# Second normalised rows of an AdaLN block: split into fp16 halves in row layout, each half turned by a transposing DMA, in a new order of work

**Profile.** The page is one execution under the profiler, slowest core; times in us unless marked ns, Lnnn a source line. Parts: engine busy times, 40 slices in busy tenths (PEclk is TensorE's granted clock), DMA queues, the critical chain, the costliest instruction groups (busy, mean ns, idle before and its releaser), DMA issues.

```text
span 1225.4 us, 30004 instructions
## 1 busy us (share of the span) xinstructions
PE 1140.8 (93%) x9878; PEld 887.2 (72%) x9878; DVE 1095.3 (89%) x2936; ACT 1029.3 (84%) x1786; POOL 1014.6 (83%) x924
## 2 busy tenths in 40 slices
PE   7565999999999999999999999999999988999996
PEld 5353787787877878788787787887877855656664
DVE  7989898999999999999999999999999668999973
ACT  4766999999999999999999999999998896777763
POOL 4786978888898898988988889888898799999762
PEclk8587999999999999999999999999999998999998
DMA  8362464564654645546456564554654300110000
GB/s 301 121 187 85 151 190 158 172 203 143 182 166 146 210 142 175 176 152 198 149 164 203 160 193 156 162 189 139 191 168 144 122 18 18 52 35 36 18 18 35
DMA packets 117528, 172.39 MB, mean 141 GB/s; under 512 B 12576, under 2 KB 94848, under 8 KB 117376
## 3 DMA queue, kind: packets, MB, share of 16 engines
q1 hardware_dynamic: 117376, 170.48, 43.6%
HBM read 90.73 MB, written 79.69 MB: 139 GB/s over the span
## 4 chain that ended last, share of the span: by engine, by line
PE 39%; issue 26%; POOL 22%; DVE 6%; ACT 4%; DMA 2%; SPq 1%; POOLq 0%; DVEq 0%; ACTq 0%
POOL hidden L1648 13%; POOL arena L1628 4%; PE mlp L632 3%; PE pair_mlp L606 3%; PE pair_mlp L506 3%; PE pair_mlp L485 3%; PE pair L497 2%; PE ring_pair L548 2%; PE pair L526 2%; PE ring_pair L550 2%; PE ring_pair L549 2%; DMA norm_raw<-n_away 2%; PE pair_mlp L600 2%; PE pair_mlp L563 1%; PE pair_mlp L565 1%
## 5 line engine op out<-in xcount | busy, mean ns | idle before, releaser
L1648 POOL TENSOR_TENSOR hidden<-hidden 128x2048 f16<-128x2048 f32 x96 | 392.4, 4088 | 3.1 <-ACT hidden L791 3.1
L782 ACT ACTIVATE hidden<-ring_pair,hidden_bias 128x512 f32<-128x512 f32 x384 | 253.5, 681 | 26.0 <-PE ring_pair L550 18.6
L994 DVE BATCH_NORM_STATS2 bn<-x_all 128x6 f32<-128x128 f32 x896 | 183.1, 275 | 3.0 <-POOL x_all L1607 1.3
L791 ACT ACTIVATE hidden<-hidden 128x2048 f16<-128x2048 f32 x96 | 183.0, 1906 | 1.9 <-DVE halves L1244 0.4
L1581 POOL TENSOR_TENSOR rstd<-ve,minus_half 128x8 f32<-128x8 f32 x104 | 170.6, 1640 | 0.0
L752 ACT ACTIVATE arena<-x_all,nmr,rstd 128x128 f32<-128x128 f32 x384 | 157.5, 482 | 12.8 <-issue 11.7
L548 PE MATMUL ring_pair<-arena,halves 128*128 128x512 f16 x384 | 146.4, 381 | 14.8 <-DVE halves L1244 10.1
L550 PE MATMUL ring_pair<-arena,halves 128*128 128x512 f16 x384 | 146.3, 381 | 0.0
L549 PE MATMUL ring_pair<-arena,halves 128*128 128x512 f16 x384 | 146.3, 381 | 0.0
L563 PE MATMUL pair_mlp<-halves,hidden 128*128 128x128 f16 x768 | 134.8, 220 | 1.9 <-issue 1.9
L564 PE MATMUL pair_mlp<-halves,hidden 128*128 128x128 f16 x768 | 134.8, 220 | 0.0
(11 more groups left out here) (193 smaller groups left out, 3209.2 us busy)
## 6 DMA issues: line engine op xcount, KB each, us to landing
n_away<-n_blocks SPq DMA_DIRECT2D x48, 512.0 KB, 2.9
norm_raw<-n_away SPq DMA_DIRECT2D x192, 128.0 KB, 3.9
k_away<-k_blocks SPq DMA_DIRECT2D x48, 512.0 KB, 4.5
arena<-k_away SPq DMA_DIRECT2D x192, 128.0 KB, 2.9
q_away<-q_blocks SPq DMA_DIRECT2D x48, 512.0 KB, 2.6
arena<-q_away SPq DMA_DIRECT2D x192, 128.0 KB, 3.5
x_all<-in_L_attn_x SPq DMA_DIRECT2D x8, 512.0 KB, 5.5
x_in<-in_L_attn_x SPq DMA_DIRECT2D x8, 512.0 KB, 4.3
```

Of the source, the lines that this page charges most:

```text
L782: act.activation(hidden_t[:, c * W + h * HALF:c * W + (h + 1) * HALF], ring[n % 2], ACT.Prelu, bias=hidden_bias[:, b:b + 1], scale=HIDDEN_ ...
L791: act.activation(half_rows(hidden_hi, h), half_rows(hidden_t, h), ACT.Copy).then_inc(hidden_hi_ready, 1)
L994: last = nc.vector.bn_stats(bn[:, 6 * t:6 * t + 6], src(t))
L1648: pool.tensor_tensor(half_rows(hidden_lo, h), half_rows(hidden_t, h), half_rows(hidden_hi, h), ALU.subtract).then_inc(hidden_lo_ready, 1)
```

**Old kernel.**

| | before |
|---|---|
| time, median of 3 | 1230.63 us (1229.89 to 1230.95) |
| profiled execution: its time / its span | 1227.13 us / 1225.4 us |
| TensorE (PE) busy over the span | 1140.8 us, 93% |
| VectorE (DVE) busy | 1095.3 us, 89% |
| ScalarE (ACT) busy | 1029.3 us, 84% |
| GpSimd (POOL) busy | 1014.6 us, 83% |
| share of the 16 DMA engines' span on the kernel's DMA queue | 43.6% |
| mean granted TensorE clock | 0.972 of full speed |

**Task.**

```python
for i in range(DEPTH):                      # 6 layers, 8 batch rows: 48 items
    xn = _layernorm(x, ln1_w[i], ln1_b[i])
    q, k, v = heads(xn @ wq[i]), heads(xn @ wk[i]), heads(xn @ wv[i])
    attn = _linear_attn(q, k, v)            # softmax of q over features, of k over tokens
    x = attn @ wo[i] + bo[i] + x
    xn = _layernorm(x, ln2_w[i], ln2_b[i])  # the "second normalised rows"
    hdn = xn @ w1[i]                        # 128 -> 512
    hdn = jnp.where(hdn >= 0, hdn, 0.01 * hdn)
    x = hdn @ w2[i] + x                     # 512 -> 128
```

**Modification.** The transpositions on TensorE are gone. The rows are now scaled by 2^7 as they are normalised (through the root that GpSimd computes). ScalarE rounds the normalised rows to fp16 within SBUF (`rows_hi`), VectorE subtracts that from the fp32 rows within SBUF (`rows_lo`), and SyncE issues one transposing DMA for each half, from SBUF to SBUF (128x1024 fp16), into `norm2_hi` and `norm2_lo`. Both DMAs still wait until the first MLP of the item before is done with these buffers. `ring_pair` is used by the first MLP alone. Room in SBUF for `rows_split` comes from placing several small buffers inside larger ones. The lists of steps of all engines are put in another order; on ScalarE and GpSimd the second normalisation stands one phase earlier. On TensorE `product_k` stands ahead of the first piece of the first MLP.

```diff
@@ buffers
-        q_blocks, k_blocks, n_blocks = (sb(n, W)[:, :] for n in ("q_blocks", "k_blocks", "n_blocks"))
+        all_blocks = sb("all_blocks", 3 * W)
+        q_blocks, n_blocks, k_blocks = (all_blocks[:, n * W:(n + 1) * W] for n in range(3))
+        rows_split = sb("rows_split", W)
+        rows_hi, rows_lo = (rows_split[:, n * HALF:(n + 1) * HALF].bitcast(F16) for n in range(2))
...
@@ SyncE
+            def turn_hi(i):
+                sp.wait_ge(rows_hi_ready, i + 1)
+                after(sp, hidden_done, PIECES * i)
+                sp.dma_start(norm2_hi.rearrange("p (t k) -> p t k", t=T), rows_hi, transpose=True).then_inc(norm2_hi_ready, 16)
+
+            def turn_lo(i):
+                sp.wait_ge(rows_lo_ready, i + 1)
+                after(sp, hidden_done, PIECES * i)
+                sp.dma_start(norm2_lo.rearrange("p (t k) -> p t k", t=T), rows_lo, transpose=True).then_inc(norm2_lo_ready, 16)
...
             def items(v):
-                if on(v - 1): fetch_n(v - 1)
+                if on(v - 4): turn_hi(v - 4)
+                if on(v - 4): turn_lo(v - 4)
+                if on(v - 2): send_k(v - 2)
                 if on(v - 2): fetch_k(v - 2)
                 if on(v - 2): send_q(v - 2)
                 if on(v): send_n(v)
                 if on(v - 2): fetch_q(v - 2)
-                if on(v - 1): send_k(v - 1)
+                if on(v): fetch_n(v)
...
@@ TensorE
-            def turn_norm2(i):
-                pe.wait_ge(norm2_ready, i + 1)
-                if i == 0:
-                    pe.wait_ge(bo_ready, 1)
-                else:
-                    pe.wait_ge(hidden_copied, PIECES * i)
-                for t in range(T):
-                    last = nc.tensor.transpose(tile(ring_pair, t), tile(norm2, t), identity[:, :])
-                last.then_inc(t2_done, 1)
-
             def first_mlp(i, n):
...
                 pe.wait_ge(weights_ready, DEPTH)
-                pe.wait_ge(norm2_lo_ready, i + 1)
-                if n > 1:
-                    pe.wait_ge(hidden_copied, PIECES * i + n - 1)
+                pe.wait_ge(norm2_hi_ready, 16 * (i + 1))
+                pe.wait_ge(norm2_lo_ready, 16 * (i + 1))
+                after(pe, hidden_copied, PIECES * i + n - 1)
...
+                if on(v - 2): context(v - 2)
                 if on(v - 5): second_mlp(v - 5, 7)
                 if on(v - 4): first_mlp(v - 4, 6)
-                if on(v - 2): context(v - 2)
+                if on(v - 2): context_out(v - 2)
                 if on(v - 4): first_mlp(v - 4, 7)
+                if on(v - 4): second_mlp(v - 4, 0)
-                if on(v - 2): context_out(v - 2)
-                if on(v - 4): second_mlp(v - 4, 0)
                 if on(v - 4): second_mlp(v - 4, 1)
-                if on(v - 3): turn_norm2(v - 3)
                 if on(v - 2): attend(v - 2)
                 if on(v - 4): second_mlp(v - 4, 2)
+                if on(v): product_k(v)
+                if on(v - 3): first_mlp(v - 3, 0)
+                if on(v - 3): first_mlp(v - 3, 1)
                 if on(v - 4): second_mlp(v - 4, 3)
-                if on(v - 3): first_mlp(v - 3, 0)
-                if on(v - 3): first_mlp(v - 3, 1)
-                if on(v): product_k(v)
...
@@ ScalarE
             def second_norm_high(i):
 
-                act.wait_ge(t2_done, i + 1)
-                after(act, hidden_done, PIECES * i)
-                after(act, norm2_lo_ready, i)
-                act.activation(norm2_hi, ring_pair[:, :], ACT.Copy, scale=ROW_SIZE).then_inc(norm2_hi_ready, 1)
+                act.wait_ge(norm2_ready, i + 1)
+                after(act, norm2_hi_ready, 16 * i)
+                after(act, rows_lo_ready, i)
+                act.activation(rows_hi, norm2, ACT.Copy).then_inc(rows_hi_ready, 1)
...
-                if on(v - 4): normalise2(v - 4, 0)
-                if on(v - 4): normalise2(v - 4, 1)
-                if on(v - 4): second_norm_high(v - 4)
+                if on(v - 3): normalise2(v - 3, 0)
+                if on(v - 3): normalise2(v - 3, 1)
+                if on(v - 3): second_norm_high(v - 3)
...
@@ VectorE
             def second_norm_low(i):
-                dve.wait_ge(norm2_hi_ready, i + 1)
-                after(dve, hidden_done, PIECES * i)
-                nc.vector.scalar_tensor_tensor(out=norm2_lo, in0=ring_pair[:, :], scalar=ROW_SIZE, in1=norm2_hi,
-                                               op0=ALU.mult, op1=ALU.subtract).then_inc(norm2_lo_ready, 1)
+                dve.wait_ge(rows_hi_ready, i + 1)
+                after(dve, norm2_lo_ready, 16 * i)
+                nc.vector.tensor_tensor(rows_lo, norm2, rows_hi, ALU.subtract).then_inc(rows_lo_ready, 1)
...
@@ GpSimd
-                pool.tensor_tensor(ve2[:, :], mv[:, :, 1], eps_cols[:, :], ALU.add).then_inc(ve2_ready, 1)
+                pool.tensor_scalar(ve2[:, :], mv[:, :, 1], LN_EPS, ROW_SIZE ** -2, ALU.add, ALU.mult).then_inc(ve2_ready, 1)
...
-                if on(v - 4): root2(v - 4)
+                if on(v - 3): root2(v - 3)
```

More of the change, by code:

```diff
@@ L61, in adaln_block @@
     UNITS = 2 * B
+    POOL_TILES = 4
     IDENTITY_STEP, MASK_STEP = 6, 8
@@ L88, in adaln_block @@
         row_bounds = sb("row_bounds", 1, KINDS)
-        down_rows = sb("down_rows", 2 * P, KINDS)
+        down_rows = x_in[0:KINDS, W + HALF:W + HALF + 2 * P]
         downs = sb("downs", KINDS)
@@ L93, in adaln_block @@
         bo_rows = sb("bo_rows", DEPTH * D)
-        ln_rows = sb("ln_rows", D, 4 * DEPTH)
+        ln_rows = x_in[0:4 * DEPTH, 2 * W - D:2 * W]
         ln_cols = sb("ln_cols", 4 * DEPTH)
@@ L150, in adaln_block @@
         HD = D // 2
-        f_wt = sb("f_wt", 2 * INNER + IC * D + HD)
+        f_wt = all_blocks[:, W:W + 2 * INNER + IC * D + HD]
         f_down_gated = layer_w[:, 0:2 * IC * D + HD]
-        f_x_scale, f_x_recip, f_x_inv = ([sb(f"{n}_{k}", TH * XB) for k in range(2)] for n in ("f_x_scale", "f_x_recip", "f_x_inv"))
-        f_h_scale, f_h_recip, f_h_inv = ([sb(f"{n}_{k}", TH * IB) for k in range(2)] for n in ("f_h_scale", "f_h_recip", "f_h_inv"))
+        FA = 3 * DEPTH * HID // 2
+        f_x_scale, f_x_recip, f_x_inv = ([halves[:, FA + (2 * n + k) * TH * XB:FA + (2 * n + k + 1) * TH * XB] for k in range(2)]
+                                         for n in range(3))
+        FB = FA + 6 * TH * XB
+        f_h_scale, f_h_recip, f_h_inv = ([halves[:, FB + (2 * n + k) * TH * IB:FB + (2 * n + k + 1) * TH * IB] for k in range(2)]
+                                         for n in range(3))
         f_mv, f_ve, f_shift, f_rstd, f_nmr = ([sb(f"{n}_{k}", TH * w) for k in range(2)] for n, w in (
             ("f_mv", 2), ("f_ve", 1), ("f_shift", 1), ("f_rstd", 1), ("f_nmr", 1)))
-        f_w_max, f_w_scale, f_w_inv = (sb(n, WCOLS // FP4_BLOCK) for n in ("f_w_max", "f_w_scale", "f_w_inv"))
+        f_w_max, f_w_scale, f_w_inv = (x_in[:, WCOLS + n * WCOLS // FP4_BLOCK:WCOLS + (n + 1) * WCOLS // FP4_BLOCK] for n in range(3))
         S0 = ctx.enter_context(nc.psum_tensor("pair0", [P, W], F32))
@@ L370, in load_back @@
                     sp.wait_ge(f_w_steps, W_STEPS)
+                    sp.wait_ge(mod_out_steps, GATE_STEPS)
                 else:
@@ L380, in items @@
                 if on(v - 2): fetch_q(v - 2)
-                if on(v - 1): send_k(v - 1)
+                if on(v): fetch_n(v)
                 if v == 4: load_layer(1)
-                if v == 9: load_gated()
+                if v == 6: load_gated()
                 if v % B == 3 and 1 <= v // B < DEPTH - 1: load_layer(v // B + 1)
-                if 32 <= v < 32 + 2: load_back(v - 32)
-            for v in range(ITEMS + 2):
+                if 46 <= v < 46 + 2: load_back(v - 46)
+            for v in range(ITEMS + 4):
                 items(v)
@@ L657, in items @@
                 if v == 0: output_bias_rows()
+                if on(v - 2): context(v - 2)
                 if on(v - 5): second_mlp(v - 5, 7)
                 if on(v - 4): first_mlp(v - 4, 6)
-                if on(v - 2): context(v - 2)
+                if on(v - 2): context_out(v - 2)
                 if on(v - 4): first_mlp(v - 4, 7)
+                if on(v - 4): second_mlp(v - 4, 0)
+                if v == 50: turn_rows(0)
                 if v == 51: product_gate(1, 0)
                 if v == 51: product_up(1, 0)
-                if v == 51: product_gate(1, 1)
-                if on(v - 2): context_out(v - 2)
-                if on(v - 4): second_mlp(v - 4, 0)
                 if on(v - 4): second_mlp(v - 4, 1)
-                if v == 50: turn_rows(0)
-                if on(v - 3): turn_norm2(v - 3)
-                if v == 50: product_gate(0, 0)
                 if on(v - 2): attend(v - 2)
                 if on(v - 4): second_mlp(v - 4, 2)
+                if v == 49: turn_weights()
+                if v == 50: product_gate(0, 0)
                 if v == 50: product_up(0, 0)
+                if v == 51: product_gate(1, 1)
                 if v == 51: product_up(1, 1)
```

(199 more changed lines are left out.)

69 lines of the change are left out of this document (4 added, 65 removed).

**Forecast.** TensorE was taken to bound the 48 items at 19.05 us each; without 0.88 us of transposes 18.17 us, in a coupled pipeline about 18.5 us, so 25 us less over some 46 items: 1205 us, range 1180 to 1275.

**Effect.** The edit saved 1.7% of the run time.

| | before | after |
|---|---|---|
| time, median | 1230.43 us (1229.89 to 1230.95) | 1209.20 us (1207.78 to 1209.83) |
| profiled execution: its time / its span | 1227.13 / 1225.4 us | 1209.29 / 1206.4 us |
| PE / DVE / ACT / POOL busy, us | 1140.8 / 1095.3 / 1029.3 / 1014.6 | 1115.3 / 1097.0 / 1023.6 / 1067.6 |
| the kernel's DMA queue, share of 16 engines' span | 43.6% | 56.6% |

The ratio of after to before is 0.9826, with a 95% interval of 0.9809 to 0.9843: 21 us, or 1.7%, faster.

The account below looks back on a forecast made before the run.

Parts of the forecast that it names:

- TensorE sets the pace, and VectorE follows 0.2 us behind: In the 48 items: TensorE busy all 200 us; after the change it needs 18.17 us an item, 0.2 us above VectorE.
- the two engines kept their load: ScalarE's rounding and VectorE's subtraction, from SBUF instead of PSUM, stay at about the same size.
- 0.88 us less on TensorE makes 18.17 us an item: In the 48 items: taking the eight transposes off TensorE saves 0.88 us, leaving it 18.17 us an item.
- The base of 19.05 us: Pace of the items before the change, from 21 items going by in 400 us.
- About 18.5 us on average, 25 us in all: Expected pace of the items after the change: a gain of 0.55 us each, 25 us over some 46 items.
- 0.33 us an item for three engines of nearly equal load: In the items: about 18.5 us expected, not 18.17, with three engines within 0.7 us in a coupled pipeline.
- The pair of DMAs lands in 5 to 6 us, nearly hidden behind 5.5 us of TensorE's work: Between two items' first MLPs: two transposing DMAs of 256 KB land in about 5 to 6 us, against 5.5 us of work.
- The way to the slower side, a pair of DMAs that needs 8 us: In the items: slower transposing DMAs idle TensorE 2.5 us, 20.7 us an item, about 1306 us; slower was given 0.35.
- The feed-forward end keeps its work: Behind the 48 items: the feed-forward end was expected to keep its work, with no gain or loss counted.

**Why the prediction was right, and which of its terms were off.**

**The main cause.** The 48 items are paced by TensorE, and taking the eight fp32 transposes (0.88 us) off it lowered the pace from 19.02 to 18.53 us an item: 20.7 us over 42 items. The profiled span fell by 19.0 us, since 3.9 us more were won ahead of these items and 5.6 us lost behind them. With eight unused transposes put back into the changed kernel, the items that nothing else disturbed took 19.10 instead of 18.27 us (the whole took 1290.8 us, as in 17 other items VectorE stood behind GpSimd). With seven of the eight transposes left out of the kernel before, and nothing else changed in its order, it took 1213.8 us instead of 1228.4 us.

**TensorE sets the pace, and VectorE follows 0.2 us behind: right for the old order, not for the new.** VectorE was named as what would stop the gain. In the changed kernel it did not. As forecast, the two engines kept their load (VectorE's subtraction took 1.21 us instead of 1.16, ScalarE's rounding 1.06 instead of 1.02), and 21 of 42 items ran at 18.27 to 18.31 us, where TensorE had no gap at all. In the old order, with seven of the eight transposes left out, VectorE did stop part of it: no item took less than 18.51 us, and the first MLP started 0.15 us after VectorE's subtraction in 45 of 48 items, where before the change it had started 0.60 us and more after it in nearly all.

**0.88 us less on TensorE makes 18.17 us an item: slightly too low.** The base of 19.05 us came from counting 21 items in 400 us; the true pace was 18.99 us, so the subtraction should have given 18.11 us. Undisturbed items took 18.27 us, so 0.16 us came back. It lies in three products: the k product went from 1.72 to 1.77 us, the attention product from 1.79 to 1.84 us, the small product of the context from 0.22 to 0.28 us. Each of the three now stands behind small fp16 products of the second MLP, where it had stood behind the transposes (attention) or the first MLP (the other two); that this neighbour costs the 0.05 us was not tested.

**About 18.5 us on average, 25 us in all: right in size (18.53 us; 21 us), for another reason, and so in part by luck.** The prediction had allowed 0.33 us an item for three engines of nearly equal load that wait for each other. What was measured is 0.26 us above the undisturbed 18.27 us, and most of it is the new DMAs. Items exceeded 18.27 us by 10.7 us in all over 42 items, and 7.5 us of this were gaps ahead of the first MLP. With plain DMAs of the same size in place of the transposing ones (which multiplies rows that are not turned) the excess was 4.5 us and the gaps 1.6 us, and the kernel took 0.9761 of the time before instead of 0.9826. So the transposing kind of DMA gives back 8 us of what TensorE gained.

**The pair of DMAs lands in 5 to 6 us, nearly hidden behind 5.5 us of TensorE's work: nearly hidden is right, the landing only for part of the items.** TensorE's work in between was 5.6 us (416.98 to 422.60 us in the trace after), and an undisturbed pair needed 0.24 + 1.34 + 2.76 = 4.3 us from the last piece of the item before to its landing. Where TensorE had to wait, it started 0.25 us after the landing, so the margin was 1.0 us. What the forecast lacked is the spread. Over the 42 items the pair needed 4.3 to 6.8 us, less than 5 us in 22 of them and more than 6 us in four. The second DMA landed after 2.75 us as a rule, but after 4.0 to 5.2 us ahead of twelve of the thirteen gaps. In seven of these its issue on SyncE was held up as well (2.05 to 2.8 us instead of 1.25). What made these DMAs late was not tried.

**The way to the slower side, a pair of DMAs that needs 8 us: it did not come, but the idle time it stands for is real.** With the same DMAs in the old order of work the kernel took 1399 us. There the pair needed 4.9 us from its first issue as a rule, but the rows were rounded late: TensorE waited 2.9 us an item, and its granted clock was 0.96 of full speed from 400 to 600 us, against 1.00. With the new order alone and the transposes kept on TensorE it took 1519 us. So the DMAs pay only in the new order. It puts the rounding a phase earlier and the k product ahead of the first MLP; which of these moves hides the DMAs was not tried by itself.

**"The feed-forward end keeps its work": off by 5.6 us.** From the last k product to the end the kernel took 278.8 us before and 284.4 us after. In the old order, the kernel before and that with one transpose of eight took 278.8 and 278.5 us; in the new order, the changed one, that with transposes put back and that with plain DMAs took 284.4, 284.6 and 283.2 us. (The two kernels whose items were far slower, with the DMAs in the old order and with the new order alone, took 290 and 296 us.) So the loss goes with the new order or the new places in SBUF rather than with the kind of DMA or the transposes; 4.2 us of it lie before the first down product of the feed-forward part. Which step costs it was not tried.

**What to carry to other kernels.**

Work taken off the engine that sets the pace is worth its start-to-start time, less what its neighbours then cost, and only as far as the order of the lists lets the other engines follow: here 0.88 us made 0.72 us in an undisturbed item, and 0.75 us made 0.46 us in the old order. When a transposition is moved to a DMA, budget the whole chain from the release of its buffer to the landing, the issues on the queue's engine included, and leave more margin than the usual landing needs (here 4.3 us as a rule, 6.8 us at worst). A change of a microsecond in one list can slide steps of other engines over each other, so look at the pace item by item, not at the mean alone.

**What the runs showed of the hardware that was not expected.**

VectorE and GpSimd held each other up. After the change, GpSimd's step of 128x8 elements at L1623 took 1.25 us in most items instead of 0.20 us, exactly while VectorE subtracted the halves; in VectorE's and GpSimd's timelines after:

```profile
417.18 1.21 DVE L1113 TENSOR_TENSOR rows_split<-arena,rows_split 128x1024 f16<-128x1024 f32 x1
```

```profile
417.20 1.25 POOL L1623 TENSOR_TENSOR shift<-mv,minus_one 128x8 f32<-128x8 f32 x1
```

Before, VectorE read one of the two inputs of this subtraction from PSUM, and no such step of GpSimd was longer than 0.22 us. In the changed kernel with eight unused transposes put back on TensorE it was the other way round: in 17 items a GpSimd step of 4.1 us came first, and a VectorE step that began 0.13 to 0.32 us after it lasted 4.0 to 4.6 us (one of 0.86 us became 4.55 us). These items took 56 us more in all than at 19.10 us each. The Trainium skill, page "SBUF — State Buffer", section "Who interferes with whom", says that a VectorE instruction with two SBUF inputs contends with a GpSimd instruction that reads SBUF, and that the order of issue decides which of the two blocks. The trace of the changed kernel agrees: the subtraction began 0.02 us ahead, and GpSimd's step ended 0.06 us after it. So do six of the 17 long VectorE steps, which read two tensors in SBUF; the other eleven read one and were held until GpSimd's step had ended as well.

A transposing DMA of 256 KB within SBUF held its issuing engine for 1.24 us and landed in 3.1 us, a plain one of the same bytes 0.47 and 2.4 us, and one transposing issue of a pair stretched to as much as 2.8 us. For the same 195.65 MB the queue moved 218752 packets with the transposing DMAs and 131200 with the plain ones, in 56.6% and 49.5% of the 16 engines' span. The Trainium skill, page "Advanced Engine Details and Errata", section "X-Bar Transpose (TRN2)", says that "TRN2 transpose DMAs are as fast as regular DMAs"; here, for 256 KB, they were not, and the 8 us between the two kernels are what that cost.
